# Gated cross-attention block: score matmuls over 128 rows, token integers transposed in the keys' bank, and a new order of every engine's step

## The edit

The six rows of maxima move from 99 to 122, so that `scores_max` takes 122 rows and `scores` all 128; the rows between hold zeros, for which the query tiles are cleared at the start. The transposes of the token integers and their scales go to the keys' bank `b_ps` and no longer to `y_ps`. The scale of the results has two buffers. The loads of keep and mask rows become two stages. The order of the stages of all five engines is new; the last two of four `down`/`result` stages of a chunk run in the step after. Cut to its core:

```diff
-MAX_ROW = MASK_ROW + 3
-ROWS = MAX_ROW + 6
+MAX_ROW = P - 6
...
+        out_scale = [sb(f"out_scale{i}", [P, PAIRS]) for i in range(2)]
...
-        in_ps = y_ps[:, 0:320].bitcast(BF16)
+        in_ps = b_ps[:, 0:320].bitcast(BF16)
...
             # SyncE
-                order = ((load_x, 9), (spread_q, 7), (store, 2), (maxima, 6), (spread_k, 7), (load_ctx, 9),
-                         (mask_rows, 9))
+                order = ((spread_k, 6), (mask_rows, 7), (keep_rows, 8), (load_ctx, 9), (store, 2), (load_x, 9),
+                         (spread_q, 7), (maxima, 6))
...
             # TensorE, scores
-                                                k_s[c % SPREADS][0:ROWS, i, hp, at],
-                                                q_s[c % SPREADS][0:ROWS, hp, at],
+                                                k_s[c % SPREADS][:, i, hp, at],
+                                                q_s[c % SPREADS][:, hp, at],
...
             # TensorE, in_transposes
-                after(pe, y_ready, c, PAIRS, 0)
+                if c + 3 < CH:
+                    after(pe, k_ready, c + 3, 1, 1)
+                after(pe, hid_ready, c, PAIRS, 0)
...
             # TensorE
-                order = ((hidden, -2, 0), (scores_max, 0, 3, 0), (scores_max, 0, 3, 1), (hidden, -2, 1),
-                         (project_out, -1), (max_transposes, 0), (hidden, -2, 2), (hidden, -2, 3), (x_transposes, 2),
-                         (ctx_transposes, 2), (project_q, 2), (project_k, 2), (scores, 0, 0), (scores, 0, 1),
-                         (project_v, 2), (scores, 0, 2), (scores, 0, 3), (values, 0, 0), (scores, 0, 4),
-                         (hidden_T, -2, 0), (values, 0, 1), (down, -2, 0), (scores, 0, 5), (hidden_T, -2, 1),
-                         (scores, 0, 6), (scores, 0, 7), (down, -2, 1), (values, 0, 2), (scores_max, 1, 0, 0),
-                         (hidden_T, -2, 2), (values, 0, 3), (down, -2, 2), (scores_max, 1, 0, 1),
-                         (scores_max, 1, 1, 0), (hidden_T, -2, 3), (scores_max, 1, 1, 1), (down, -2, 3),
-                         (scores_max, 1, 2, 0), (in_transposes, -1), (scores_max, 1, 2, 1), (att_transposes, 0))
+                order = ((scores_max, 0, 2, 1), (hidden, -2, 0), (scores_max, 0, 3, 0), (scores_max, 0, 3, 1),
+                         (hidden, -2, 1), (down, -3, 2), (project_out, -1), (max_transposes, 0), (hidden, -2, 2),
+                         (hidden, -2, 3), (x_transposes, 2), (hidden_T, -3, 3), (project_q, 2), (ctx_transposes, 2),
+                         (scores, 0, 0), (scores, 0, 1), (project_k, 2), (project_v, 2), (down, -3, 3),
+                         (scores, 0, 2), (scores, 0, 3), (hidden_T, -2, 0), (values, 0, 0), (values, 0, 1),
+                         (scores, 0, 4), (scores, 0, 5), (down, -2, 0), (scores, 0, 6), (hidden_T, -2, 1),
+                         (scores, 0, 7), (values, 0, 2), (down, -2, 1), (scores_max, 1, 0, 0), (scores_max, 1, 0, 1),
+                         (values, 0, 3), (scores_max, 1, 1, 0), (scores_max, 1, 1, 1), (in_transposes, -1),
+                         (hidden_T, -2, 2), (att_transposes, 0), (scores_max, 1, 2, 0))
...
             # ScalarE
-                order = ((gelu, -2, 1), (squares, -2, 0), (max_out, 0), (gelu, -2, 2), (gelu, -2, 3),
-                         (squares, -2, 1), (x_out, 2), (squares, -2, 2), (ctx_out, 2), (squares, -2, 3), (q_out, 2),
-                         (exponentials, 0, 0), (exponentials, 0, 1), (exponentials, 0, 2), (exponentials, 0, 3),
-                         (hidden_T, -2, 0), (exponentials, 0, 4), (exponentials, 0, 5), (hidden_T, -2, 1),
-                         (exponentials, 0, 6), (exponentials, 0, 7), (hidden_T, -2, 2), (hidden_T, -2, 3),
-                         (v_out, 2), (in_out, -1), (att_out, 0), (gelu, -1, 0))
+                order = ((x_out, 2), (squares, -2, 2), (squares, -2, 3), (q_out, 2), (ctx_out, 2), (hidden_T, -3, 3),
+                         (exponentials, 0, 0), (exponentials, 0, 1), (exponentials, 0, 2), (exponentials, 0, 3),
+                         (v_out, 2), (hidden_T, -2, 0), (exponentials, 0, 4), (exponentials, 0, 5),
+                         (hidden_T, -2, 1), (exponentials, 0, 6), (exponentials, 0, 7), (in_out, -1),
+                         (hidden_T, -2, 2), (att_out, 0), (gelu, -1, 0), (gelu, -1, 1), (squares, -1, 0),
+                         (max_out, 1), (gelu, -1, 2), (gelu, -1, 3), (squares, -1, 1))
...
             # GpSimd
+            for i in range(SPREADS):
+                nc.gpsimd.memset(q_s[i][:, :, :], 0.0).then_inc(tiles_0, 1)
...
                 order = ((k_parts, 4), (centre, 2), (root_hidden, 1), (base_out, 1), (hidden_integers, 1, 0),
-                         (hidden_integers, 1, 1), (root_token, 2), (hidden_integers, 1, 2), (hidden_integers, 1, 3),
-                         (q_parts, 5), (token_integers, 2), (root_norm, 6))
+                         (root_token, 2), (hidden_integers, 1, 1), (q_parts, 5), (hidden_integers, 1, 2),
+                         (hidden_integers, 1, 3), (token_integers, 2), (root_norm, 6))
...
             # VectorE
-                order = ((maxima, 0, 2, 1), (maxima, 0, 3, 0), (maxima, 0, 3, 1), (max_parts, 0), (normalise, 2),
-                         (residual, -1), (token_moments, -1), (hidden_top, -2, 0), (hidden_top, -2, 1),
-                         (hidden_top, -2, 2), (token_var, -1), (hidden_mean, -2), (hidden_top, -2, 3), (moments, 3),
-                         (hidden_scale, -2), (token_top, -1), (result, -2, 0), (k_out, 2), (attended, 0, 0),
-                         (result, -2, 1), (token_scale, -1), (maxima, 1, 0, 0), (result, -2, 2), (maxima, 1, 0, 1),
-                         (maxima, 1, 1, 0), (maxima, 1, 1, 1), (result, -2, 3), (attended, 0, 1), (maxima, 1, 2, 0))
+                order = ((maxima, 0, 3, 1), (max_parts, 0), (hidden_top, -2, 0), (normalise, 2), (result, -3, 2),
+                         (residual, -1), (token_moments, -1), (hidden_top, -2, 1), (hidden_top, -2, 2),
+                         (hidden_mean, -2), (hidden_top, -2, 3), (token_top, -1), (token_var, -1),
+                         (hidden_scale, -2), (result, -3, 3), (moments, 3), (k_out, 2), (attended, 0, 0),
+                         (result, -2, 0), (token_scale, -1), (result, -2, 1), (maxima, 1, 0, 0), (maxima, 1, 0, 1),
+                         (attended, 0, 1), (maxima, 1, 1, 0), (maxima, 1, 1, 1), (maxima, 1, 2, 0),
+                         (maxima, 1, 2, 1), (maxima, 1, 3, 0))
```

More of the change, by code:

```diff
@@ L180, in flamingo_kernel @@
         qT_int = y_ps[:, 0:256].bitcast(I16)
-        in_ps = y_ps[:, 0:320].bitcast(BF16)
-        scaleT_ps = y_ps[:, 256:320].bitcast(BF16)
+        in_ps = b_ps[:, 0:320].bitcast(BF16)
         y_out = y_ps[:, 320:448]
@@ L308, in load_ctx, with keep_rows @@
                 sp.dma_start(ctx_t[c % 2][:, :, :], ctx_v[c]).then_inc(ctx_in[c % 2], 16)
-            def mask_rows(c):
+            def keep_rows(c):
                 if c == 0:
@@ L316, in mask_rows @@
                   .then_inc(keep_in[c % 2], 16)
+            def mask_rows(c):
                 after(sp, t_done, c - SPREADS, BATCHES, BATCHES)
@@ L367, in constant_rows @@
             def constant_rows():
-                sp.wait_ge(tiles_0, 3 + V_SLOTS + SPREADS)
+                sp.wait_ge(tiles_0, 3 + V_SLOTS + 2 * SPREADS)
                 ones = one_rows[:, :].unsqueeze(1).to_broadcast([3, HP, TOK])
@@ L565, in in_transposes @@
                 after(pe, scale_ready, c, 1, 1)
-                after(pe, y_ready, c, PAIRS, 0)
+                if c + 3 < CH:
+                    after(pe, k_ready, c + 3, 1, 1)
+                after(pe, hid_ready, c, PAIRS, 0)
                 for j in range(PAIRS):
-                    nc.tensor.transpose(qT_ps[:, j * P:(j + 1) * P], xq[:, j, :], ident_b[:, :])
-                nc.tensor.transpose(scaleT_ps, scale_p[:, :, :].rearrange("p j n -> p (j n)"), ident_b[:, :])\
+                    nc.tensor.transpose(in_ps[:, j * P:(j + 1) * P], xq[:, j, :], ident_b[:, :])
+                nc.tensor.transpose(in_ps[:, TOK:TOK + P], scale_p[:, :, :].rearrange("p j n -> p (j n)"), ident_b[:, :])\
                   .then_inc(xq_T, 1)
@@ L574, in hidden @@
                     after(pe, xqT_ready, c, 1, 1)
[L575 to L579, removed]
+                if j == 1 and c + 3 < CH:
+                    after(pe, v_ready, c + 3, 2, 2)
                 if j >= 2:
@@ L801, in _ @@
                 nc.vector.memset(k_s[i][:, :, :, :], 0.0).then_inc(tiles_0, 1)
-            dve.wait_ge(tiles_0, 3 + V_SLOTS + SPREADS)
+            dve.wait_ge(tiles_0, 3 + V_SLOTS + 2 * SPREADS)
             for i in range(V_SLOTS):
@@ L1018, in hidden_scale @@
             def hidden_scale(c):
-                top, _, g, amax, inv, factor, out_scale = (hs[:, n, :] for n in range(7))
+                top, _, g, amax, inv, factor = (hs[:, n, :] for n in range(6))
                 after(dve, hs_step, c, HS_STEPS, PAIRS)
```

(12 more changed lines are left out.)

## The computation

```python
def block(x, ctx, mask, g_xattn, g_ffn, ...):
    h = layernorm(x)
    q, k, v = h @ wq.T + bq, ctx @ wk.T + bk, ctx @ wv.T + bv
    s = einsum('bhqd,bhkd->bhqk', heads(q), heads(k)) / sqrt(8)
    s = where(mask == 0, -1e9, s)
    x = x + tanh(g_xattn) * (merge(softmax(s) @ heads(v)) @ wo.T + bo)
    # feed-forward with ternary weights and activations rounded to 8-bit integers
    h = gelu(bitlinear(layernorm(x), w1, b1))
    return x + tanh(g_ffn) * bitlinear(h, w2, b2)

def bitlinear(x, w, b):      # rms norm, integers per token, ternary weights
    xn = rmsnorm(x)
    return quant_int8(xn) @ quant_ternary(w).T + b
```

## The kernel as it stood

| | before |
|---|---|
| median of 3 runs | 627.04 us (615.39 to 629.22) |
| profiled execution | 620.99 us, its span 619.2 us |
| mean granted TensorE clock | 0.671 of full speed |
| TensorE busy | 485.9 us (78%) |
| VectorE busy | 370.8 us (60%) |
| GpSimd busy | 306.9 us (50%) |
| ScalarE busy | 304.1 us (49%) |
| share of the chain that ended last | TensorE 63%, issue 10%, VectorE 9%, ScalarE 8% |

### Its profile

How to read it: one execution, slowest core, us unless ns; L and a number is a source line. 1 busy time by engine, 2 the same in 40 slices (tenths; PEclk the granted TensorE clock), 3 DMA queues, 4 the chain that set the end, 5 groups by cost and what they waited for, 6 DMA issues and landing times.

```text
span 619.2 us, 17171 instructions
## 1 busy us (share of the span) xinstructions
PE 485.9 (78%) x6832; PEld 335.4 (54%) x6832; DVE 370.8 (60%) x1085; ACT 304.1 (49%) x543; POOL 306.9 (50%) x413
## 2 busy tenths in 40 slices
PE   0433797989997989888889989988988887978443
PEld 0222576575765756555657575655755565856211
DVE  7464464647574778585775657485757575563432
ACT  0110324645646484656474645646464646373441
POOL 2262418254645656564747264555656464251512
PEclk9975657565758595776866565868577685575655
DMA  4369558253656556564737254655555343100000
GB/s 113 57 106 103 98 89 134 44 74 53 96 74 80 90 69 105 81 91 64 105 53 104 49 72 75 89 77 82 89 70 86 55 66 54 25 22 19 0 17 17
DMA packets 60490, 44.05 MB, mean 71 GB/s; under 512 B 5900, under 2 KB 60156, under 8 KB 60412
## 3 DMA queue, kind: packets, MB, share of 16 engines
q1 hardware_dynamic: 60411, 42.97, 46.5%
HBM read 12.49 MB, written 4.26 MB: 27 GB/s over the span
## 4 chain that ended last, share of the span: by engine, by line
PE 63%; issue 10%; DVE 9%; ACT 8%; SPq 5%; DMA 3%; POOL 1%; DVEq 0%; ACTq 0%; POOLq 0%
PE o_ps L480 12%; PE s_ps L449 8%; PE t_ps L466 5%; PE y_ps L498 5%; PE t_ps L550 5%; PE y_ps L491 4%; PE a_ps L520 4%; PE t_ps L540 3%; ACT hqT L667 3%; ACT probs L616 3%; PE b_ps L524 2%; PE b_ps L585 2%; PE a_ps L507 2%; PE a_ps L585 2%; PE b_ps L583 2%
## 5 line engine op out<-in xcount | busy, mean ns | idle before, releaser
L763 POOL TENSOR_SCALAR centred<-x,mv 128x128 f32<-128x128 f32 x64 | 44.9, 718 | 143.3 <-DVE mv L959 143.3
L920 DVE TENSOR_REDUCE row_max<-s_ps 128x8 f32<-128x512 f32 x128 | 84.8, 686 | 48.2 <-PE s_ps L449 45.8
L480 PE MATMUL o_ps<-v_s,probs 128*64 128x18 f32 x2048 | 91.9, 236 | 5.5 <-issue 5.2
L667 ACT ACTIVATE hqT<-y_ps 128x512 bf16<-128x512 int16 x64 | 38.2, 597 | 115.1 <-PE y_ps L491 115.1
L480 PEld LDWEIGHTS o_ps<-v_s,probs 128*64 128x64 f32 x2048 | 85.6, 172 | 12.0 <-issue 9.2
L449 PE MATMUL s_ps<-k_s,q_s 99*64 99x128 bf16 x1024 | 72.2, 301 | 20.3 <-DVE row_max L920 10.3
L616 ACT ACTIVATE probs<-t_ps 128x512 f32<-128x512 f32 x128 | 71.1, 596 | 31.8 <-PE t_ps L466 30.0
L1037 DVE SCALAR_TENSOR_TENSOR y_t<-y_ps,hs,x_b 128x128 f32<-128x128 f32 x64 | 22.4, 349 | 100.4 <-PE y_ps L498 100.0
L466 PE MATMUL t_ps<-q_s,k_s 105*64 105x64 bf16 x2048 | 56.0, 208 | 23.7 <-ACT probs L616 14.6
L756 POOL TENSOR_SCALAR hq_f<-hid,hs 128x512 f32<-128x512 f32 x64 | 43.9, 692 | 60.8 <-PE y_ps L491 45.8
L449 PEld LDWEIGHTS s_ps<-k_s,q_s 99*64 99x64 bf16 x1024 | 49.7, 156 | 40.1 <-issue 24.1
(11 more groups left out here) (135 smaller groups left out, 924.8 us busy)
## 6 DMA issues: line engine op xcount, KB each, us to landing
q_s<-q_p SPq DMA_DIRECT2D x96, 128.0 KB, 4.7
k_s<-k_p SPq DMA_DIRECT2D x192, 64.0 KB
x_t<-in_x SPq DMA_DIRECT2D x16, 256.0 KB, 3.7
ctx_t<-in_ctx SPq DMA_DIRECT2D x16, 256.0 KB, 6.8
out<-y_t SPq DMA_DIRECT2D x16, 256.0 KB, 4.9
keep<-mask_rows_d SPq DMA_DIRECT2D x16, 128.0 KB, 6.6
k_s<-mask_rows_d SPq DMA_DIRECT2D x16, 48.0 KB
q_s<-maxT SPq DMA_DIRECT2D x16, 48.0 KB
```

What stands on the lines that cost most here:

```text
L480: last = nc.tensor.matmul(o_ps[b * S:(b + 1) * S, at:at + VW], probs[j % 2][:, b, hp, :], v_s[c % V_SLOTS][:, 2 * j + b, hp, :], start=Tru ...
L667: nc.scalar.activation(hqT[j % 2][:, :, :].rearrange("p t d -> p (t d)"), qT_int, ACT.Copy, bias=-LOW).then_inc(hqT_ready, 1)
L763: nc.gpsimd.tensor_scalar(centred[:, j, :], x1[c % 2][:, j, :], mv2[:, j, 0:1], 0.0, ALU.subtract, ALU.add).then_inc(centred_ready, 1)
L920: nc.vector.tensor_reduce(row_max[:, j, :, heads].rearrange("p i n -> p n i"), s_ps[f][:, :, :, :], AX.X, ALU.max).then_inc(s_maxed, 1)
```

## A guess before measuring

TensorE was taken to bound the kernel, busy 354.65 of 400 us at mean clock 0.68. From 627 us, 20 us for waits and bank (30 less 10) and 10 for the clock gave 597; predicted 598 us, range 562 to 630.

## Timing with the edit

The edit saved 10.2% of the run time.

The changed kernel took 560.22 us (552.9 to 573.92) beside 623.36 us of the kernel before: a ratio of 0.8984, 95% interval 0.8796 to 0.9171. The forecast was 598 us with a lower bound of 562, so the way was right and the size less than half of what came. The profiled execution took 556.65 us.

The account below looks back on a forecast made before the run.

Parts of the forecast that it names:

- Two named waits of TensorE: Scores waiting 9.3 us for exponentials, maxima's scores 6.7 us for VectorE's reductions; the new order removes both, about 1.5 us per step.
- new waits: Waits the new order would itself create, giving back perhaps 10 of the 30 us gained over 15 steps.
- The clock was to give 10 us: Without the 1.87 us row-maxima wait, TensorE's high clock lasts longer: 0.7 us per step, about 10 us in all.
- The integers' leaving the results' bank: Residual integers leave the result's bank, freeing the chain of hidden transposes: half a microsecond per step.
- More rows: More rows in the scores cost no columns; query tiles are cleared on GpSimd before the loop.
- The other side: Each chunk's two late results make small matmuls wait, clock lower: 35 us a step, 645 us; slower by over 2% 0.13.

## Review

### Why the prediction was right in its way and wrong in its size

**The main cause.** The kernel became faster because TensorE's granted clock is at its upper level for more of each step, not because TensorE waits less. In the steady part (from 100 to 500 us of the kernel before, to 450 us of the changed one) the mean clock rose from 0.68 to 0.83; the busy time of TensorE per step fell from 29.6 to 24.4 us for the same matmuls, and its idle time went from 3.8 to 4.4 us. At equal clock (0.71 and 0.72) a step of the two kernels takes 32.36 and 32.91 us. What changed is how long the clock stays low once it has fallen: from 100 to 480 us the kernel before has 11 stretches at the lower level, of 14 to 31 us and 239 us together, the changed one 13 of 3 to 24 us, 119 us together. Over some 15 steps the 4.6 us by which a step became shorter make 69 us, which is about the size of the measured gain (623.36 to 560.22 us).

**What brought the clock.** Built up from the old order, with medians, and the ratio to the kernel before in brackets: filling the two waits, 621.9 us (1.008, nothing); the token integers' transposes in the keys' bank as well, 598.0 us (0.960); the remaining places of the new order, 590.2 us (0.958), to which the order of the loads adds nothing (591.3 us with the old one); 122 and 128 rows in the score matmuls, 579.5 us (0.940); the late half of the feed-forward, 560.2 us (0.898). So the keys' bank with its place (24 us by the medians, about 30 by the ratios) and the late half (19 us by the medians, about 25 by the ratios; 26 us with few rows, 590.2 to 564.1) are the larger two parts. The 8 us of the remaining places are not shown, as the intervals of the two ratios, 0.9507 to 0.9698 and 0.9496 to 0.9659, lie over each other. The bank's share is also shown from the other side: with TensorE's list arranged nearly as in the 598.0 us kernel, but the tokens left in the results' bank, the kernel took 634.2 us, 36 us more. Its token transposes wait about 0.5 us per step for the last result, but TensorE's idle time is 4.3 us per step in both kernels. The busy time is what differs, 30.4 against 28.2 us per step at a mean clock of 0.64 against 0.71. The late half gives about 0.9 us per step by the clock and 0.5 us by idle time (25.3 and 4.9 us per step without it, 24.4 and 4.4 with it).

**Step by step.**

- Two named waits of TensorE, for exponentials and for row maxima, were to vanish and the transposes' bank to come free, 30 us in all, less 10 us for new waits. This is the step that failed, and it carried 20 of the forecast 30 us. Both waits did shrink, and that was worth nothing. With them filled and nothing else, the kernel took 621.9 us (ratio 1.0084, interval 0.9995 to 1.0173): from 136 to 500 us the hidden transposes then waited 20.7 us for results in their own bank (1.8 us before), in place of the 16.0 us that had been filled. In the changed kernel TensorE is idle 4.4 us per step, against 3.8 before. The list of waits was read as a sum to be collected, but the filled wait moved to the next dependence. That the way came out right is luck as far as this term goes.
- The clock was to give 10 us, 0.7 of the 4.3 us per step that lie between two stretches of the kernel before. A higher clock was right, and the term was mis-sized: a step became 4.6 us shorter, more than the whole 4.3 us, and the busy time alone fell by 5.2 us. But the cause given, that without the 1.87 us wait for the row maxima the clock would stay up longer, was not it: with that wait filled and nothing else the mean clock stayed at 0.67. No step of the kernel before had a mean above 0.75; the changed one has a step at 1.00, of 24.91 us.
- The integers' leaving the results' bank was counted as half a microsecond per step of a shorter chain. Put into the old order with the two waits filled it gave 24 us in all, about 1.6 us per step, of which 1.3 us are busy time, that is clock (29.5 to 28.2 us), and 0.3 us idle time (4.6 to 4.3 us).
- More rows were said to cost no columns, and so nothing was counted for them. They cost nothing that can be seen and gave about 11 us in the order without the late half (590.2 to 579.5 us). In the old order it stays unclear: alone they took 603.6 us, with two of four executions inside the spread of the kernel before and two below it, and with the waits filled they gave nothing by the medians (620.2 us beside 620.5). In the final order 560.2 and 564.1 us do not differ by more than the spread of the runs. Why zero rows should act on the clock no run here shows.
- The other side was that the late results make small matmuls wait, at 35 us a step and 645 us. (The 1.6 us that a step would be longer make 24 us over 15 steps: 645 us from the profiled 621, but 651 from the 627 of the main sum.) The reverse came: with the late half put back in its own step, the hidden transposes waited 9.0 us for results from 136 to 460 us, and the kernel took 579.5 us.

**What stays open.** Why the clock comes back early in some steps and late in others. A stretch without a break is not enough. In the kernel before TensorE was busy without a break from 305 to 314 us, and the clock did not move (columns: us, busy of PE, PEld, DVE, ACT, POOL; clock, DMA, GB/s):

```profile
305.00:308.00 3.00, 3.00 (x29) 2.26 (x28) 2.81 (x6) 1.57 (x3) 2.75 (x4) 0.50 1.17 124
308.00:311.00 3.00, 3.00 (x23) 1.17 (x21) 1.12 (x3) 2.20 (x3) 0.37 (x1) 0.50 0.62 102
311.00:314.00 3.00, 3.00 (x15) 2.25 (x13) 2.65 (x10) 1.71 (x5) 0.00 (x0) 0.50 0.00 0
```

The kernel with the keys' bank does both: in one step the clock is back 10 us after it fell, and in the next TensorE is busy without a break from 291 to 306 us and the clock stays low for 24 us, as in the kernel without the bank. So the bank's worth is measured, but by what it brings the clock back is not shown: the half microsecond for which the token transposes wait without the bank is no sufficient reason, and in the old order with the waits filled they waited for nothing. Neither is how the late half acts on the clock, or what ends the waits in front of the values matmuls, 12.2 us in total from 136 to 500 us in the changed kernel and 4.7 us before.

### What to carry to other kernels

When TensorE is the busiest engine and its granted clock is far below 1, cut the trace into steps and compare steps at equal clock before pricing any wait: here the two kernels are equal there, and the whole difference is in how long the clock stays low. Giving two stages different PSUM banks, so that one needn't wait for the other's readers, was worth 24 to 36 us here, most of it clock. In front of the stage that moved, TensorE waited for nothing in the one kernel that it is measured against and half a microsecond per step in the other, so the length of a wait did not tell what the edit is worth, and only a run did. Two waits that were filled without loosening the dependence behind them gave nothing: the idle time came back under another name.

### What the runs showed of the hardware that was not expected

TensorE can be busy without a break for 15 us at the lower clock: with the keys' bank put into the old order, from 291 to 306 us, at 0.50 throughout. In the step before, the same stages had the clock back after 10 us, at 268.5 us. The Trainium skill, "TensorE: Matmul & The Clock Gate", section "A second HAM failure mode: psum-queue depth-cycling", tells of a kernel whose short idle times between groups of matmuls made the clock swing and lowered its throughput. The traces of this case show the swing (steps of the changed kernel have means from 0.71 to 1.00); that short idle times make it they don't show, as a kernel with 4.3 us of idle time per step had a mean clock of 0.64 without the keys' bank and one of 0.71 with it.

In the opening the granted clock as the trace has it is not to be trusted. In the changed kernel it reads 1.00 up to 89 us, and yet the four transposes of x take 1.12 us there, as at the lower level, and 0.63 us at 323 us, when it reads 1.00 again. So durations of one kind of matmul decide, and the means above begin at 100 us. The timeline of the changed kernel:

```profile
24.99 1.12 PE L509 MATMUL a_ps<-ident,xn 128*128 128x128 f32 x4 [5.40 <-DVE xn L898]
...
323.42 0.63 PE L509 MATMUL a_ps<-ident,xn 128*128 128x128 f32 x4 [0.87 <-ACT hid L682]
```
